# One dense addition split in two, a stage's halves put in another order, two clearing blocks left undrained

**Profile.** One profiled execution on the slowest core, in us unless ns is written; L12 is line 12 of the kernel. 1 busy time (PEld: TensorE's weight loads), 2 busy tenths in 40 slices (PEclk: granted clock), 3 DMA queues, 4 the chain that ended last, 5 costly groups with the idle time before them and its releaser, 6 DMA issues. The chain is left out here.

```text
span 3244.3 us, 46491 instructions
## 1 busy us (share of the span) xinstructions
PE 2098.2 (65%) x10847; PEld 1568.3 (48%) x10847; DVE 1830.2 (56%) x6991; ACT 1731.7 (53%) x3688; POOL 1903.5 (59%) x1834
## 2 busy tenths in 40 slices
PE   4666673555551444444499999388888885666666
PEld 3444442555551233222387888356565654434443
DVE  3444445544441666556488889655555554655554
ACT  3444442000000777666498889467777774544444
POOL 6777771667676777777400000276666652777776
PEclk9999999877775555556599999699999998888888
DMA  5555551344444788878544454345445442222221
GB/s 183 188 185 184 184 184 49 59 57 58 55 59 104 254 271 254 257 245 258 180 154 172 168 177 166 109 136 151 152 149 152 149 143 90 64 67 70 73 75 54
DMA packets 221905, 465.35 MB, mean 143 GB/s; under 512 B 43753, under 2 KB 99734, under 8 KB 221808
## 3 DMA queue, kind: packets, MB, share of 16 engines
q1 hardware_dynamic: 143408, 354.88, 32.2%
q0 software_dynamic: 78400, 109.47, 16.0%
HBM read 276.14 MB, written 195.89 MB: 145 GB/s over the span
## 5 line engine op out<-in xcount | busy, mean ns | idle before, releaser
L1382 POOL DMA_INDIRECT m_xg<-table,m_from_i x392 | 386.2, 985 | 237.7 <-DVE m_from_i L1399 127.1
L337 POOL DMA_INDIRECT a_xg<-in_x,a_cur x392 | 370.7, 946 | 126.9 <-issue 106.1
L644 POOL DMA_INDIRECT agg<-b_tot,b_idx x196 | 316.1, 1613 | 187.2 <-DMA agg<-b_tot,b_idx 69.3
L694 PE MATMUL bank<-b_msg,b_same 128*128 128x128 f32 x1568 | 240.4, 329 | 200.5 <-DVEq L666 200.5
L694 PEld LDWEIGHTS bank<-b_msg,b_same 128*128 128x128 f32 x1568 | 235.3, 243 | 205.5 <-DVEq L666 116.8
L401 ACT ACTIVATE a_hs<-a_xg,a_ln_nmr,a_ln_y 128x128 f32<-128x128 f32 x392 | 156.0, 480 | 252.0 <-DVE a_ln_nmr L101 252.0
L1101 POOL COPY d_z<-d_ag 128x8 f32<-128x8 f32 x49 | 9.9, 201 | 439.9 <-DMA table<-d_z 420.0
L1623 POOL DMA_INDIRECT n_xg<-table,n_from_i x196 | 187.7, 958 | 120.8 <-DVE n_from_i L1654 62.3
L969 PE MATMUL bank<-ident,e_h 128*128 128x128 f32 x196 | 54.6, 434 | 313.0 <-ACT e_h L918 313.0
L808 POOL DMA_INDIRECT agg<-e_res,e_to_i x196 | 216.1, 1102 | 69.7 <-issue 55.5
L798 POOL DMA_INDIRECT e_ga<-agg,e_from_i x196 | 214.4, 1094 | 60.2 <-issue 57.8
(11 more groups left out here) (300 smaller groups left out, 6261.9 us busy)
## 6 DMA issues: line engine op xcount, KB each, us to landing
agg<-a_zeros SPq DMA_DIRECT2D x49, 528.0 KB
d_ag<-agg SPq DMA_DIRECT2D x49, 528.0 KB, 5.4
table<-d_z SPq DMA_DIRECT2D x49, 528.0 KB, 3.0
m_nx<-table SPq DMA_DIRECT2D x49, 528.0 KB, 3.7
agg<-a_zeros SPq DMA_DIRECT2D x49, 512.0 KB
e_na<-agg SPq DMA_DIRECT2D x49, 512.0 KB, 7.5
x<-e_na SPq DMA_DIRECT2D x49, 512.0 KB, 6.7
d_x<-x SPq DMA_DIRECT2D x49, 512.0 KB, 4.5
```

What stands on the lines that cost most here:

```text
L337: pool.indirect_dma_start(out=xg[b][:, k, :], out_offset=None, in_=a["x"][:, :], in_offset=bass.IndirectOffsetOnAxis(ap=cur[b][:, k:k + 1] ...
L644: pool.indirect_dma_start(out=agg0[:, :], out_offset=bass.IndirectOffsetOnAxis(ap=idx[b][:, k:k + 1], axis=0), in_=tot[b][:, k, :], in_off ...
L694: last = pe.matmul(bank[2 * b + o // K][0:P, o % K * D:(o % K + 1) * D], same[b][k][:, o, :], msg[b][:, k, :], start=(k == o), stop=(k == ...
L1382: pool.indirect_dma_start(out=xg[b][:, k, :], out_offset=None, in_=x2[0:N, :], in_offset=bass.IndirectOffsetOnAxis(ap=from_i[b][:, k:k + 1 ...
```

**Timings so far.**

| What | Value |
|---|---|
| time, median of 3 runs (lowest to highest) | 3243.91 us (3243.39 to 3249.77) |
| profiled execution, its own time | 3245.99 us |
| profiled execution, span of the trace | 3244.3 us |
| busy TensorE (PE) / VectorE (DVE) | 2098.2 us (65%) / 1830.2 us (56%) |
| busy ScalarE (ACT) / GpSimd (POOL) | 1731.7 us (53%) / 1903.5 us (59%) |
| mean granted TensorE clock | 0.841 of full speed |

**Task.**

```python
h = relu(layernorm(x)); x = x + layer0(h)   # attention over edges, sums by source, gelu
h = relu(layernorm(x)); x = x + layer1(h)   # gated messages, means by destination, two products, layernorm
h = relu(layernorm(x)); x = x + segment_sum((h @ W.T)[src], dst)            # layer 2
h = relu(layernorm(x))                                                      # layer 3
neigh = segment_sum(h[src], dst) / max(deg, 1)
x = x + relu(relu(((1 + eps) * h + neigh) @ W1 + b1) @ W2 + b2)
```

**Modification.** In `layer1_edges` the addition of 1,024 columns becomes two of 512, the second put four steps of the chain behind the first, and the store waits for both. In `layer2` ScalarE and TensorE interleave the halves in another order: a group's results are taken one group later, the first half's transpose and evacuation one group earlier, and the second half's second product one group later; VectorE adds the second half behind the scan in place of in the chain. The blocks that clear semaphores no longer end with a drain of GpSimd.

```diff
@@ -193,7 +193,7 @@
         yield sem
         if last:
             return
-        with nc.Block() as block:
+        with nc.Block(no_gpsimd_drain=True) as block:
             def clear(eng, part):
                 for s in list(known.values())[part::5]:
                     eng.sem_clear(s)
@@ -731,6 +731,7 @@
         ngelued, nsums = sem("e_ngelued"), sem("e_nsums")
         passed = sem("passed")
         flat = lambda t: t[:, :, :].rearrange("p k d -> p (k d)")
+        half = lambda t, n: t[:, n * K:(n + 1) * K, :].rearrange("p k d -> p (k d)")
         NR = 2 * GN
         rows8 = lambda ap, j: ap[ds(j * NR, NR), :].rearrange("(p k) d -> p k d", k=2 * K)
         real = (N - (EG - 1) * NR) // (2 * K)
@@ -759,7 +760,7 @@
                                  .broadcast_to([P, GC])).then_inc(weights_in[b % 2], 16)
 
                 def store_nodes(j, b):
-                    sp.wait_ge(nsums, j + 1)
+                    sp.wait_ge(nsums, 2 * (j + 1))
                     sp.dma_start(rows8(x1, j), na[b][:, :, :]).then_inc(nodes_out[b], 16)
 
                 def group(j, b, i):
@@ -859,9 +860,9 @@
                     minus_mean_over_root(dve, s, 0, K).then_inc(stats, 1)
                     step.rest()
 
-                def add_nodes(j, b):
+                def add_nodes(j, b, n):
                     dve.wait_ge(ngelued, j + 1)
-                    dve.tensor_tensor(flat(na[b]), flat(na[b]), flat(nx[b]), ALU.add).then_inc(nsums, 1)
+                    dve.tensor_tensor(half(na[b], n), half(na[b], n), half(nx[b], n), ALU.add).then_inc(nsums, 1)
 
                 def weigh(j, b, i):
                     dve.wait_ge(weights_in[b % 2], 16 * (R // 2 * i + b // 2 + 1))
@@ -883,7 +884,7 @@
                     if there(j + 3 + R, EG):
                         set_from(j + 3 + R, (b + 3) % R)
                     weigh(j, b, i)
-                    between = [lambda: gate(j, b, i), lambda: add_nodes(j, b)]
+                    between = [lambda: gate(j, b, i), lambda: add_nodes(j, b, 0), lambda: None, lambda: None, lambda: None, lambda: add_nodes(j, b, 1)]
                     if there(j + 3, EG):
                         statistics(j + 3, (b + 3) % R, between)
                     else:
@@ -1437,7 +1438,7 @@
                         set_from(j + B, (b + B) % R)
                     between = []
                     if there(j - 1, EG):
-                        between += [lambda n=n: add_nodes(j - 1, b_, n) for n in two]
+                        between += [lambda: add_nodes(j - 1, b_, 0)]
                     if there(j + 2, EG):
                         statistics(j + 2, (b + 2) % R, i + (b + 2) // R, between)
                     else:
@@ -1446,6 +1447,8 @@
                     if there(j - 1, EG):
                         add_rows(j - 1, b_, i_)
                     scan(j, b)
+                    if there(j - 1, EG):
+                        add_nodes(j - 1, b_, 1)
 
                 dve.wait_ge(w_in, 32)
                 for b in range(B):
@@ -1499,23 +1502,27 @@
                     act.activation(flat(half(z[b % S], n)), bank[6 + n][0:P, 0:K * D], ACT.Relu).then_inc(nres, 1)
 
                 def group(j, b, i):
-                    node_evacuate(j, 0)
-                    hidden_relu(j, 0)
-                    node_evacuate(j, 1)
+                    for n in two:
+                        if there(j - 1, EG):
+                            result(j - 1, (b - 1) % R, i if b else i - 1, n)
+                        if there(j + 1, EG):
+                            node_relu(j + 1, (b + 1) % R, n)
+                        hidden_relu(j, n)
+                        if n == 0:
+                            node_evacuate(j, 1)
+                        elif there(j + 1, EG):
+                            node_evacuate(j + 1, 0)
                     if there(j + 1, EG):
-                        node_relu(j + 1, (b + 1) % R, 0)
-                    result(j, b, i, 0)
-                    hidden_relu(j, 1)
-                    if there(j + 1, EG):
-                        node_relu(j + 1, (b + 1) % R, 1)
                         relu(j + 1, (b + 1) % R)
-                    result(j, b, i, 1)
 
                 act.wait_ge(n3.consts, n3.N_CONSTS)
                 for n in two:
                     node_relu(0, 0, n)
+                node_evacuate(0, 0)
                 relu(0, 0)
                 over(act, EG, R, 1, group)
+                for n in two:
+                    result(EG - 1, (EG - 1) % R, (EG - 1) // R, n)
 
             @block.tensor
             def _(pe):
@@ -1553,19 +1560,23 @@
                     last.then_inc(back, 1)
 
                 def group(j, b, i):
-                    turn_nodes(j, b, 0)
-                    turn(j, b)
                     hidden(j, 0)
                     turn_nodes(j, b, 1)
-                    outer(j, 0)
+                    turn(j, b)
+                    if there(j - 1, EG):
+                        outer(j - 1, 1)
                     hidden(j, 1)
+                    if there(j + 1, EG):
+                        turn_nodes(j + 1, (b + 1) % R, 0)
                     if there(j - 1, EG):
                         sums_times_w(j - 1, (b - 1) % R)
-                    outer(j, 1)
+                    outer(j, 0)
 
                 pe.wait_ge(w_in, 32)
                 pe.wait_ge(n3.made, 1)
+                turn_nodes(0, 0, 0)
                 over(pe, EG, R, 1, group)
+                outer(EG - 1, 1)
                 sums_times_w(EG - 1, (EG - 1) % R)
 
 
```

**Estimate beforehand.** Waits between ScalarE and TensorE were taken to bound layer 2, at 12.5 us per group. From 3244 us, about 83 us for layer 2 and 1 us for the clearing blocks came off: 3160 us, range 3115 to 3212 us.

**Outcome.** Run time went down by 3.8%.

The kernel after takes 3123.8 us, the median of 4 runs (3116.8 to 3124.9), against 3246.4 us before. The ratio is 0.9618, with a 95% interval from 0.9599 to 0.9636: about 123 us less.

What follows compares the result with a forecast made beforehand.

Steps and rivals of the forecast that it cites:

- the clearing blocks: The two blocks that clear semaphores, no longer ending with a drain of GpSimd: counted at about 1 us less together.
- the split addition: Layer 1's edges: two shorter additions may hold a gather up less or twice; nothing was counted.
- a circle of waits: Layer 2: waits between ScalarE and TensorE set the pace of 12.5 us per group; reordering saves 1.7 us, about 83 us.
- three limits per group: Layer 2, engines' own work per group: TensorE at most 10.7 us, GpSimd's gathers 10.1 us, ScalarE 9.3 us.
- a wait that should remain: Layer 2: one wait, for the late second product, should remain in part, giving 10.8 us per group.
- The 10.7 us for TensorE: Layer 2: TensorE's own work per group, at most 12.5 us less 1.8 us of waits for ScalarE.
- The gather of 1.37 us: Layer 1's edges: a gather beside the wide addition took 1.37 us, read as the addition holding it up.
- The way to a slower kernel that was named: Layer 2's reorder gains nothing, and two additions each lengthen a gather 0.4 us: 20 us more, 3264 us; slower: 0.07.

**Why the prediction was right, and where its sizes were off.**

The forecast was 3160 us, within 3115 to 3212 us, as the sum of about 83 us less from layer 2, about 1 us less from the clearing blocks and nothing from the split addition. The kernel took 3123.8 us; the direction and the main mechanism were right, two terms were too small.

**What set layer 2's pace before: right, and the main cause.** The step said that ScalarE and TensorE held each other up in a circle of waits, and that VectorE and GpSimd only passed the wait on. The new order of ScalarE and TensorE alone, with VectorE's order left as it was, took 106 of the 123 us off (ratio 0.9676, 0.9660 to 0.9692), and the new order of VectorE alone took nothing off (0.9997, 0.9987 to 1.0007). Before, ScalarE stood 101.5 us in 32 groups, 3.2 us each, for the first product; in the kernel after that wait is not among the listed ones of the stage. The earlier first half was not enough by itself: with the first half's transpose and evacuation a group ahead but the results taken in their own group, ScalarE waited 1.7 us per group for the second product, and the kernel took 3162.8 us.

**What sets it after: the step that was mis-sized.** The prediction had three limits per group, GpSimd's gathers at 10.1 us, TensorE at most 10.7 us and ScalarE at 9.3 us, took the largest and added a little for a wait that should remain: 10.8 us. Measured were 9.93 us per group, 2.33 us less than before in place of 1.7 us, and the stage lost 109.5 us in place of 83. The wait that should remain, ScalarE's for the late second product, came to 14.8 us in 38 groups and did not set the pace. The limit that counts from about the tenth group on is the gathers', 8 x (0.974 + 0.30) = 10.2 us; the groups there take 10.20 us. (The prediction's 10.1 us divided only the gaps labelled "issue" by all gathers; 0.30 us stand before every one, which makes 10.3 us of its own rows.) A ninth gather per group, of rows that nothing reads, made the kernel 57.5 us longer, and in the same stretch a group took 11.50 us, 1.30 us more where a gather and its gap take 1.28 us. In the first nine groups, whose rows had been gathered ahead, the pace was TensorE's: 9.66 us per group, with TensorE busy for 87.00 of 87.00 us and waiting for no other engine.

The 10.7 us for TensorE was the time in which it didn't wait for ScalarE, and so only a bound from above; the forecast took it for the pace. The busy time that the trace gives for the same work fell with the change: here two windows of layer 2, first before, then after (length, then busy time and instructions of TensorE, its weight loads, VectorE, ScalarE and GpSimd, granted clock, DMA share, GB/s).

```profile
2134.00:2722.00 588.00, 502.58 (x2925) 351.77 (x2925) 320.80 (x1050) 427.15 (x932) 348.65 (x353) 1.00 0.48 145
```

```profile
2122.00:2598.00 476.00, 461.86 (x2951) 360.69 (x2950) 322.81 (x1047) 422.33 (x935) 342.40 (x351) 1.00 0.57 178
```

TensorE's 502.58 us became 461.86 us, 9.6 us per group, at the full granted clock in both; VectorE's, ScalarE's and GpSimd's busy times moved by 2% at most. The Trainium skill, "Perfetto Trace Analysis", section "Identifying the Most-Contended Engine", says that matmul busy time is a poor measure of the room on TensorE, since matmuls are pipelined, and that the busy share of the weight loads is a better one. The trace agrees: the matmuls' 502.58 us of 588 before left room for less than what was won, since the stretch then took 476 us; the weight loads were busy 351.77 us of 588 before and 360.69 us of 476 after, 60% and 76%.

**The clearing blocks: mis-sized tenfold.** The prediction counted 1 us for both without a row behind it. The gaps from the last instruction of one stage to the first load of the next shrank from 8.6 to 5.2 us and from 12.5 to 5.4 us, together by 10.7 us in the trace, and leaving out the drain alone took 12.9 us off the kernel (8 to 17). The trace of before held the row that was missing: 12.5 us between two stages, in which no engine was busy.

**The split addition: nothing counted, and nothing that can be told from zero.** Alone it gave a ratio of 0.9993 (0.9984 to 1.0002). The step left open whether two short additions hold the gathers up less than a wide one, or twice. They held them up less, and nothing was won: gathers that started during the addition took 1.39 us on average before and 1.05 us with the split alone, those that started during the scan behind it 1.31 and 1.61 us, and the mean over all gathers of that stage is 1094 ns with either. The gather of 1.37 us that the prediction put down to the wide addition had started 0.57 us before that addition, during another instruction of VectorE:

```profile
1305.46 0.67 DVE L844 TENSOR_TENSOR gates<-e_keyrow 128x512 int32 x1
```

It ended 0.86 us after this one. On such a hold-up the Trainium skill, "SBUF — State Buffer", section "SBUF: two separate sides", states that VectorE and GpSimd share a pair of ports, that the one which starts first keeps the other out for its whole instruction, and that a VectorE operation with two inputs in SBUF does so only against a GpSimd operation that reads SBUF. The trace fits with that: a gather reads its row numbers from SBUF, and in the kernel before all 28 that started during the wide addition ended 0.81 to 0.89 us after it. That the ports are the reason isn't shown by any run here.

**The way to a slower kernel that was named** (one circle of waits traded for another, and two held-up gathers per group) didn't come about: layer 2's remaining wait of ScalarE for TensorE is 14.8 us in 38 groups, and gathers beside the short additions were held up less than beside the wide one.

The four parts measured alone add up: 106.1 (ScalarE and TensorE) + 0.2 (VectorE) + 12.9 (clearing) + 2.3 (split) = 121.5 us, against 122.6 us for all of them; each of the four is known within a few us.

**What to carry to other kernels.**

Where no engine is full in a stage, follow one engine's queue through one group and look for the instruction that waits for something that was only just asked of another engine; putting another half's work between the asking and the using takes the wait away, and both ends of the chain may need it. Then the next limit is the largest sum of work and fixed gaps on one engine. Here that was, for most of the stage, the issue of small gathers on GpSimd, at 72% busy but with 0.30 us before each of them (10.2 us per group); TensorE, at 97%, stood only about 0.5 us behind it (9.66 us). A mean over a stage can hide such a change of the limit, so read the pace of its first groups and of its middle apart. Price the gaps between stages from the trace too: they are few, but no engine worked in them here (12.5 us before layer 2). And where an instruction of one engine holds up another's, see what the held-up one runs into next: shortening the first can hand the hold-up on.

**What the runs showed of the hardware.**

Leaving out the drain of GpSimd saved more where GpSimd had long been idle. Its last instruction in layer 1's node stage ended 22 us before the stage's last store (2045.6 and 2067.7 us), and the block without the drain brought the next stage 7.2 us forward; over the first block, where GpSimd had scattered up to the end, it was 3.5 us. What the drain spends this time on, no run shows.

In layer 1's edge stage before, every one of the 72 gathers that GpSimd began while VectorE ran the wide addition, the scan or the comparison that makes `gates` ended 0.75 to 0.89 us after that instruction, however early it had begun, and took up to 1.94 us. The other 124 took 0.94 to 1.02 us.

In layer 0's edge stage the granted clock of TensorE differed between executions of the same code, and the stage's length did not. The same window, first of the kernel after, then of the one with ScalarE's and TensorE's order alone:

```profile
15.00:505.00 490.00, 333.77 (x1046) 226.78 (x1046) 222.37 (x1638) 228.45 (x529) 370.15 (x392) 1.00 0.55 185
```

```profile
15.00:505.00 490.00, 330.59 (x1044) 224.39 (x1044) 222.93 (x1638) 228.06 (x529) 370.70 (x392) 0.53 0.54 185
```

The clock stood at 2.4 GHz (1.00) in one and mostly at 1.2 GHz (0.53) in the other, while the last gather of the stage was issued at 503.4 and 503.9 us. TensorE's busy time was about the same too (333.77 and 330.59 us), so these rows show no cost of the lower level at all, and why they don't stays open. A lower mean clock of a whole run (0.751 against 0.834 here) need not mean a longer time.
